# Layers 1 and 2 attention: the key tiles of the exponentials added on POOL before the multiplication by ones

## The chip, the cores and the metric

The kernel runs on one core of a Trainium2 chip. The metric is the device time of one execution in microseconds. Engines: PE (TensorE, matmuls), DVE (VectorE), ACT (ScalarE), POOL (GpSimd), SP (SyncE, which issues most DMAs). They run side by side and are ordered by semaphores only.

## What is computed

Four layers of cross attention and feed-forward over 8 batches of 100 tokens with 512 features; each sublayer adds to the residual x. Only the attention of layers 1 and 2 is touched. Both have 16 heads of 32 features, queries from the 100 tokens, keys and values from 361 context rows:

```
x = x + _L1_xattn_ref(_layernorm(x), ctx_2048, mask_BxS2_ik0, ...)
x = x + _L2_xattn_ref(_layernorm(x), ctx_2048, ...)
# layer 2
scores = jnp.einsum('bhsd,bhtd->bhst', Q, K) * scale
attn = jax.nn.softmax(scores, axis=-1)
ctx = jnp.einsum('bhst,bhtd->bhsd', attn, V)
# layer 1
scores = jnp.clip(scores, -50.0, 50.0)
scores = jnp.where(attend, scores, -10000.0)
scores = jnp.clip(scores, -50.0, 50.0)
probs = jax.nn.softmax(scores, axis=-1)
probs = probs / (probs.sum(axis=-1, keepdims=True) + 1e-08)
ctx = jnp.einsum('bhst,bhtd->bhsd', probs, v)
```

The softmax needs, for each head and token, the sum of the exponentials over the 361 keys. The kernel applies it after the product with the values.

## The kernel before

`Attention` is the attention of layer 2 (buffers named l2x), `BoundedAttention` that of layer 1 (l1x), `LinearAttention` that of layer 3, which has no softmax. A layer is worked in 8 batches b, each in 4 units m of 4 heads (`GROUP`); the unit's number is i = 4b + m. The 361 keys lie on the partitions in three tiles of 128, 128 and 105 rows (`KEY_TILES`). `batches` writes out batch 0, then a hardware loop of two turns over batches 1 to 4, two per turn, then batches 5, 6 and 7. While batch b is attended, the keys (four products `pe_keys`) and values (three products `pe_values`) of batch b + 1 are made; the last batch has none of these.

Each engine runs its own list in order; the lists are written out by hand.

Layer 2, PE, unit i (`pe_batch`): scores of unit i + 1 (L2102), the output of unit i - 1 (`pe_output`, L2085), keys of the next batch, the transposes of unit i's exponentials (L2068, into banks 4 to 6, after a wait for o of unit i - 1), and for m < 3 values of the next batch. DVE (`dve_batch`): for unit i + 1 the maximum of two heads (L2150), its shift (L2154), and again for the other two; then `dve_output` of unit i - 1, which takes the reciprocal of the total (L2187) and multiplies (L2192, the buffer o); the low part of the keys (L1858), for m = 2 the low part of the queries (L2002), the copy of the third turned tile (L2175), the low part of the output (L2197), values (L1864). ACT (`act_batch`): exponentials of unit i + 1 (L2109), high part of the output (L2145), high part of the keys (L1852), copy of two turned tiles (L2138), and for m = 1 the high part of the context of batch b + 2 (L1810).

Layer 1 has the keys on the partitions from the start and needs no transposes. PE, unit i: keys, scores of unit i + 1 (L2290), values, output of unit i (L2273). DVE: low part of the keys (L1858), clipping (L2332), values (L1864), for m = 2 queries (L2002), low part of the output before (L2340), then four steps of the normalization (L2359 to L2366, the last is o). ACT: high part of the keys, exponentials of unit i + 1 (L2302), for m = 3 a sum of magnitudes for the next sublayer (L2237), high part of the output (L2322).

The output of a unit is 24 matmuls in both layers: 3 key tiles times 4 heads with the values as weights, and the same 12 with a block of ones as weights, which gives the total of the exponentials on the 32 rows of each head. Each of these f32 matmuls leaves two records in the trace. In layer 2 the ones come first and have a semaphore of their own (`total_units`); in layer 1 they come last.

POOL's list in these layers is short (L1778): the low parts of the weight slabs (`split_weight`, L1770) and of the contexts (`split_context`, L1802). In the batches it holds only the split of the context of batch b + 2, and in batch 0 three weight splits behind it.

## Time and profile before

| | us |
|---|---|
| median of 3 runs | 2395.26 (2393.09 to 2398.01) |
| the profiled execution | 2396.35 |
| its span in the trace | 2394.5 |
| PE busy | 2101.5 (88%), 14719 instructions |
| weight load (PEld) busy | 1693.1 (71%) |
| DVE busy | 1086.1 (45%) |
| ACT busy | 911.3 (38%) |
| POOL busy | 495.7 (21%), 358 instructions |
| chain that ended last | PE 65%, DMA 11%, DVE 10%, ACT 7%, issue 5%, POOL 1% |

The mean granted clock of TensorE over the span is 0.932 of full speed. Busy shares are means over the whole span; the loops of layer 1 and layer 2 lie at about 821 to 1069 us and 1263 to 1521 us. A row of the trace in order of time gives the start from the span's start, the duration, the engine, the line and operation, what it writes and reads, the count of merged instructions, and in brackets how long the engine was idle before it and what is held to have released it.

### The profile page before, as it was taken

To read this page: it belongs to the slowest core of one execution; us is meant where nothing else is said; L and a number is where in the kernel's file an instruction comes from. 1 tells how busy PE (TensorE), PEld (TensorE's weight loads), DVE (VectorE), ACT (ScalarE), POOL (GpSimd) and SP (SyncE) were. 2 spreads that over 40 slices of the span, in tenths; PEclk is the share of its full clock that TensorE was granted. 3 is DMA by queue.
4 is the path that set the end of the run, shared out by engine and by line. 5 is a ranking of instruction groups with operands and counts; after the bars stand their busy time and mean duration, and the time that the engine had idled before them with its cause. 6 is when DMAs were issued, how large, how long until landed. Compare 5 with 4: busy or idle time off the path is not lost.

```text
span 2394.5 us, 39229 instructions
## 1 busy us (share of the span) xinstructions
PE 2101.5 (88%) x14719; PEld 1693.1 (71%) x14719; DVE 1086.1 (45%) x2401; ACT 911.3 (38%) x1738; POOL 495.7 (21%) x358
## 2 busy tenths in 40 slices
PE   6989999896996888987978999889987999979997
PEld 5976666686445777775566777789986999945554
DVE  4447667565114255558825666422332555511111
ACT  3346556433222344455645454332233322222221
POOL 2233232232231211100031110033322111013322
PEclk7889999998997899978989999899999999989998
DMA  3110010127224121122020000021121100379995
GB/s 107 58 39 26 13 38 1 54 66 278 74 84 129 43 88 45 49 86 111 20 65 23 26 25 2 27 75 57 45 75 43 35 25 13 110 244 311 324 317 152
DMA packets 90860, 203.68 MB, mean 85 GB/s; under 512 B 9198, under 2 KB 14418, under 8 KB 88594
## 3 DMA queue, kind: packets, MB, share of 16 engines
q1 hardware_dynamic: 80562, 174.82, 22.4%
q0 software_dynamic: 10144, 26.75, 4.2%
q8 instruction: 104, 1.70, 0.3%
q14 instruction: 50, 0.41, 0.1%
HBM read 183.84 MB, written 19.53 MB: 85 GB/s over the span
## 4 chain that ended last, share of the span: by engine, by line
PE 65%; DMA 11%; DVE 10%; ACT 7%; issue 5%; POOL 1%; SPq 1%; ACTq 0%; DVEq 0%; POOLq 0%
PE psum L106 15%; PE psum L107 13%; PE psum L109 13%; DMA l3f_sum_dram<-l3f_y,l3f_rows 8%; PE psum L887 3%; PE psum L3376 2%; PE psum L2608 2%; PE psum L3346 2%; PE psum L2068 1%; PE psum L913 1%; PE psum L2273 1%; PE psum L1528 1%; DVE l2x_highest L2150 1%; PE psum L3362 1%; DVE ln_stats L145 1%
## 5 line engine op out<-in xcount | busy, mean ns | idle before, releaser
L1528 PE MATMUL psum<-l3f_gate_up,l3f_x_turned 128*128 128x352 f32 x496 | 154.2, 464 | 0.8 <-ACT l3f_x_turned L1587 0.8
L1528 PEld LDWEIGHTS psum<-l3f_gate_up,l3f_x_turned 128*128 128x128 f32 x496 | 93.0, 193 | 48.1 <-issue 1.7
L3135 POOL TENSOR_TENSOR l0x_w_lo<-l0x_w_raw,l0x_w_hi 128x512 fp32r<-128x512 f32 x52 | 71.8, 1398 | 152.0 <-ACT l0x_w_hi L3388 127.5
L2109 ACT ACTIVATE l2x_probs<-psum,l2x_shift 100x361 f32<-100x361 f32 x128 | 65.0, 559 | 98.2 <-DVE l2x_shift L2154 97.0
L3490 ACT ACTIVATE l0x_probs<-l0x_probs,l0x_lowest 100x361 f32<-100x361 f32 x128 | 75.1, 588 | 59.8 <-DVE l0x_lowest L3654 59.6
L106 PE MATMUL psum<-xn_hi,l2f_w_gu_hi 128*128 128x400 f32 x256 | 89.7, 350 | 8.8 <-ACT l2f_silu L588 4.9
L1802 POOL TENSOR_TENSOR l2x_ctx_lo<-l2x_ctx_raw,l2x_ctx_hi 128x1448 fp32r<-128x1448 f32 x8 | 26.3, 3289 | 339.8 <-ACT l2x_ctx_hi L1810 339.7
L107 PE MATMUL psum<-xn_lo,l2f_w_gu_hi 128*128 128x400 f32 x256 | 88.8, 347 | 0.0
L1503 POOL DMA_INDIRECT l3f_sum_dram<-l3f_y,l3f_rows x31 | 49.2, 1587 | 183.3 <-DMA l3f_sum_dram<-l3f_y,l3f_rows 143.6
L1554 PE MATMUL psum<-l3f_down,l3f_h_turned 128*128 128x512 f32 x186 | 85.1, 593 | 0.9 <-DVE l3f_h_turned L1619 0.9
L443 POOL TENSOR_TENSOR l2f_w_gu_lo<-l2f_raw_gu,l2f_w_gu_hi 128x512 fp32r<-128x512 f32 x32 | 43.0, 1353 | 203.6 <-ACT l2f_w_gu_hi L458 203.6
L1613 DVE TENSOR_TENSOR l3f_h<-l3f_silu,psum 128x352 f32<-128x352 f32 x31 | 16.2, 521 | 151.7 <-ACT l3f_silu L1600 120.4
L2302 ACT ACTIVATE ln_squares<-l1x_clipped,l1x_key_shift,l1x_key_scale 128x400 f32<-128x400 f32 (+1 forms) x96 | 62.3, 712 | 54.1 <-DVE l1x_clipped L2332 54.1
L887 PE MATMUL psum<-l0f_weights,l0f_x_turned 128*128 x160 | 75.2, 614 | 1.2 <-ACT l0f_x_turned L1029 0.8
L3376 PE MATMUL psum<-ln_squares,l0x_l_turned 128*128 128x400 f32 (+1 forms) x192 | 73.1, 516 | 0.9 <-ACT ln_squares L3499 0.9
L3654 DVE CUSTOM_DVE_ANT_0 l0x_probs<-psum,l0x_outside 100x361 f32<-100x361 f32 x128 | 62.6, 529 | 24.0 <-PE psum L3346 21.7
L641 DVE TENSOR_TENSOR l2f_h<-l2f_silu,psum 128x800 f32<-128x800 f32 x16 | 15.8, 988 | 125.7 <-PE psum L109 116.2
L3362 PEld LDWEIGHTS psum<-identity,l0x_probs 100*128 100x128 f32 (+1 forms) x384 | 38.0, 153 | 44.8 <-DVE l0x_probs L3665 20.3
L109 PE MATMUL psum<-xn_hi,l2f_w_gu_lo 128*128 128x400 f32 x256 | 69.3, 347 | 0.0
L2642 ACT ACTIVATE ln_squares<-psum 64x64 f32<-64x64 f32 x128 | 28.0, 218 | 105.9 <-PE psum L2608 103.5
L106 PE MATMUL psum<-l1x_w_hi,l1x_ctx_hi 128*128 128x512 f32 (+1 forms) x96 | 45.5, 474 | 25.5 <-DVE l1x_k_lo L1858 17.9
L3362 PE MATMUL psum<-identity,l0x_probs 100*128 100x100 f32 (+1 forms) x384 | 50.1, 265 | 19.9 <-DVE l0x_probs L3665 12.8
(533 smaller groups left out, 6181.1 us busy)
## 6 DMA issues: line engine op xcount, KB each, us to landing
l3f_gate_up<-in_slabs_dram SPq DMA_DIRECT2D x31, 1280.0 KB, 7.8
l3f_down<-in_slabs_dram SPq DMA_DIRECT2D x31, 512.0 KB
l0x_w_raw<-in_slabs_dram SPq DMA_DIRECT2D x52, 256.0 KB, 2.8
l0f_weights<-in_slabs_dram SPq DMA_DIRECT2D x8, 1536.0 KB
l1x_piece<-in_bit_w_dram SPq DMA_DIRECT2D x8, 1024.0 KB, 4.8
l1f_raw<-in_bit_w_dram SPq DMA_DIRECT2D x8, 1024.0 KB, 9.0
l2f_raw_gu<-in_slabs_dram SPq DMA_DIRECT2D x32, 256.0 KB, 2.6
l3f_down<-in_slabs_dram SPq DMA_DIRECT2D x31, 192.0 KB
```

The source lines that it names most:

```text
L106: pe.matmul(outs[i], weight_hi, moving[i][0], start=first, stop=False)
L107: pe.matmul(outs[i], weight_hi, moving[i][1], start=False, stop=False)
L109: mm = pe.matmul(outs[i], weight_lo, moving[i][0], start=False, stop=last)
L887: mm = pe.matmul(c.psum[:, t % 2, :], self.x_turned[:, t % 2, k, :], self.weights[:, bass.DynSlice(expert, 1), k * 512:(k + 1) * 512].rear ...
L1528: mm = pe.matmul(c.psum[:, bank + x, 0:self.INNER], self.x_turned[:, t % 2, k, :], self.gate_up[:, q, at:at + self.INNER], start=k == 0, s ...
L1554: mm = pe.matmul(c.psum[:, 6 + t % 2, :], self.h_turned[0:z - a, t % 2, k, :], self.down[0:z - a, q, k, :], start=k == 0, stop=k == 2)
L2109: act.activation(self.probs[:, m % 2, g, :], c.psum[0:S, g, 0:C], ACT.Exp, bias=self.shift[:, g:g + 1], scale=self.SCALE).then_inc(self.s( ...
L3135: pool.tensor_tensor(self.w_lo[:, place, :], self.w_raw[:, n % 3, :], self.w_hi[:, place, :], ALU.subtract).then_inc(self.s("w_split"), 1)
L3362: mm = pe.transpose(c.psum[0:z - a, 4 + t, g * S:(g + 1) * S], self.probs[:, g, a:z], c.identity[0:S, 0:S])
L3376: mm = pe.matmul(c.psum[:, 6, 0:4 * S], self.l_turned[0:z - a, q, t, :], turned[0:z - a, t, :], start=t == 0, stop=t == 2)
L3490: act.activation(self.probs[:, g, :], self.probs[:, g, :], ACT.Exp, bias=self.lowest[:, g:g + 1], scale=-1.0, accum_out=self.total[:, g:g ...
L3654: dve.tensor_tensor_reduce(self.probs[:, g, :], c.psum[0:S, g, 0:C], self.outside[:, q, :], -self.SCALE, 3.0e38, ALU.add, ALU.min, self.lo ...
```

## The change

In both layers POOL first adds the three key tiles of the exponentials of a unit into one tile `summed` of 128 x 400 (two buffers in turn): tile 0 plus tile 1, then tile 2 on its 105 rows. PE multiplies that one tile by ones: 4 matmuls instead of 12, each over all 128 rows, after a new wait for POOL (`summed`). They now stand behind the 12 matmuls of the values in both layers. In layer 2 `total_units` is gone: DVE's reciprocal waits for `pv_units`, the end of the whole output. On POOL the sum of each unit is put into the loop over m; the split of the context of batch b + 2 moves from the start of the batch to behind the sum of m = 1, and in batch 0 the weight splits 12 to 15 are spread over the four units, each behind the sum. In layer 1 the tile takes the place of a spacer; in layer 2 it is an added buffer. Layer 3 has an empty `pool_sum`.

```diff
@@ class Attention
+        self.summed = c.sb(own, n + "_summed", [P, 2, GROUP * S])
@@ def pool
         self.split_context(pool, 1, 1)
-        self.split_weight(pool, 12)
 
         def body(b, q, more, two_more):
-            if two_more:
-                self.split_context(pool, b + 2, q)
-            if isinstance(b, int) and b == 0:
-                for i in range(13, 16):
-                    self.split_weight(pool, i)
+            for m in range(KD):
+                self.pool_sum(c, pool, b, m)
+                if isinstance(b, int) and b == 0:
+                    self.split_weight(pool, 12 + m)
+                if m == 1 and two_more:
+                    self.split_context(pool, b + 2, q)
         batches(pool, body)
+
+    def pool_add(self, c, pool, i, m, x):
+
+        n = KEY_TILES[2][1] - KEY_TILES[2][0]
+        wait(pool, self.s("pv_units"), i - 1)
+        pool.tensor_tensor(self.summed[:, m % 2, :], x[:, 0, :], x[:, 1, :], ALU.add).then_inc(self.s("sum_steps"), 1)
+        pool.wait_ge(self.s("sum_steps"), i + 1)
+        pool.tensor_tensor(self.summed[0:n, m % 2, :], self.summed[0:n, m % 2, :], x[0:n, 2, :], ALU.add).then_inc(
+            self.s("summed"), 1)
+
+    def pool_sum(self, c, pool, b, m):
+        i = b * 4 + m
+        pool.wait_ge(self.s("turned_01"), i + 1)
+        pool.wait_ge(self.s("turned_2"), i + 1)
+        self.pool_add(c, pool, i, m, self.turned(c))
@@ def pe_output
-        for x in range(2):
-            for t, (a, z) in enumerate(KEY_TILES):
-                for g in range(GROUP):
-                    head = slice((m * GROUP + g) * HD, (m * GROUP + g + 1) * HD)
-                    mm = pe.matmul(c.psum[g * HD:(g + 1) * HD, 4 + m % 2 if x else 6, 400:400 + S],
-                                   self.v[0:z - a, q, t, head] if x else c.ones[0:z - a, 0:HD],
-                                   turned[0:z - a, t, g * S:(g + 1) * S], start=t == 0, stop=t == 2)
-            if x == 0:
-                mm.then_inc(self.s("total_units"), 1)
+        for t, (a, z) in enumerate(KEY_TILES):
+            for g in range(GROUP):
+                head = slice((m * GROUP + g) * HD, (m * GROUP + g + 1) * HD)
+                pe.matmul(c.psum[g * HD:(g + 1) * HD, 4 + m % 2, 400:400 + S], self.v[0:z - a, q, t, head],
+                          turned[0:z - a, t, g * S:(g + 1) * S], start=t == 0, stop=t == 2)
+        pe.wait_ge(self.s("summed"), i + 1)
+        for g in range(GROUP):
+            mm = pe.matmul(c.psum[g * HD:(g + 1) * HD, 6, 400:400 + S], c.ones[:, 0:HD],
+                           self.summed[:, m % 2, g * S:(g + 1) * S], start=True, stop=True)
         mm.then_inc(self.s("pv_units"), 1)
@@ def dve_output
-        dve.wait_ge(self.s("total_units"), i + 1)
+        dve.wait_ge(self.s("pv_units"), i + 1)
         wait(dve, self.s("o"), i)
         dve.reciprocal(self.inverse[:, :], c.psum[:, 6, 400:400 + S]).then_inc(self.s("inverses"), 1)
         dve.wait_ge(self.s("inverses"), i + 1)
-        dve.wait_ge(self.s("pv_units"), i + 1)
@@ class BoundedAttention
-        c.sb(own, n + "_rest_of_w_raw", [P, self.RAW * 512 - 2 * KD * S - 3 * GROUP * S - 4 * S])
+        self.summed = c.sb(own, n + "_summed", [P, 2, GROUP * S])
+
+    def pool_sum(self, c, pool, b, m):
+        i = b * 4 + m
+        pool.wait_ge(self.s("exps"), i * 3 + 3)
+        self.pool_add(c, pool, i, m, self.exps(c, m))
@@ def pe_batch
+            pe.wait_ge(self.s("summed"), i + 1)
+            for g in range(GROUP):
+                mm = pe.matmul(c.psum[g * HD:(g + 1) * HD, 6, at + S:at + 2 * S], c.ones[:, 0:HD],
+                               self.summed[:, m % 2, g * S:(g + 1) * S], start=True, stop=True)
             mm.then_inc(self.s("pv_units"), 1)
```

## Rows read from the trace of the kernel before

**Rows 1.** Busy time by stage (PE, PEld, DVE, ACT, POOL; clock, DMA share, GB/s).

```profile
850.00:1040.00 190.00, 169.47 (x2464) 139.96 (x2463) 105.45 (x237) 85.87 (x142) 19.11 (x7) 0.92 0.16 55
1285.00:1485.00 200.00, 187.53 (x2319) 151.15 (x2319) 129.21 (x250) 100.46 (x189) 22.84 (x9) 1.00 0.06 21
```

**Rows 2.** PE's waits, layer 2, then layer 1: total us, times, longest.

```profile
PE psum L2068 <- ACT l2x_probs L2109: 12.0, 13, 2.0
...
PE psum L106 <- DVE l1x_k_lo L1858: 17.9, 20, 3.2
```

**Rows 3.** POOL: a group of 128x400 (count, total us, mean ns); dependent steps in time.

```profile
L3636 POOL TENSOR_TENSOR l0x_ql_lo<-l0x_q_latent,l0x_ql_hi 128x400 fp32r<-128x400 f32 x21 | 23.6, 1125 | 73.6 <-ACT l0x_ql_hi L3478 56.4 <-ACT l0x_qr_hi L3478 16.7
...
L3636 POOL TENSOR_TENSOR l0x_ql_lo<-xn,l0x_ql_hi 128x400 fp32r<-128x400 f32 x7 | 7.3, 1045 | 35.1 <-ACT l0x_qr_hi L3478 19.6 <-ACT l0x_ql_hi L3478 15.5
...
234.64 1.12 POOL L3195 TENSOR_SCALAR l0x_outside<-l0x_distance 100x361 f32<-100x361 f32 x1
235.85 0.97 POOL L3197 TENSOR_TENSOR l0x_outside<-l0x_outside,ln_squares 100x361 f32<-100x361 f32 x1
```

**Rows 4.** Order of time, layer 2, m = 0 of a batch in the loop.

```profile
1333.41 0.84 ACT L2138 ACTIVATE ln_squares<-psum 128x800 f32<-128x800 f32 x1 [0.69 <-PE psum L2068]
...
1334.30 0.72 PE L2085 MATMUL psum<-ln_squares,ones 128*32 128x100 f32 x24 [0.25 <-ACT ln_squares L2138]
...
1334.84 0.70 PE L2085 MATMUL psum<-ln_squares,l2x_v 128*32 128x100 f32 x24
...
1335.47 0.43 PE L106 MATMUL psum<-l2x_ctx_hi,l2x_w_hi 128*128 128x362 f32 x1
...
1337.67 0.30 PE L2068 MATMUL psum<-identity,l2x_probs 100*128 100x100 f32 x1
```

**Rows 5.** Order of time, layer 2, end of m = 1 and m = 2.

```profile
1347.87 0.84 ACT L2138 ACTIVATE ln_squares<-psum 128x800 f32<-128x800 f32 x1 [0.70 <-PE psum L2068]
...
1348.61 1.40 ACT L1810 ACTIVATE l2x_ctx_hi<-l2x_ctx_raw 128x1448 fp32r<-128x1448 f32 x1
...
1350.09 3.29 POOL L1802 TENSOR_TENSOR l2x_ctx_lo<-l2x_ctx_raw,l2x_ctx_hi 128x1448 fp32r<-128x1448 f32 x1 [29.08 <-ACT l2x_ctx_hi L1810]
...
1352.65 0.75 DVE L2154 TENSOR_SCALAR l2x_shift<-l2x_highest 100x2 f32<-100x2 f32 x1
...
1355.26 0.26 DVE L2192 TENSOR_TENSOR l2x_o<-psum,l2x_inverse 128x100 f32<-128x100 f32 x1
...
1355.86 1.27 PE L2068 MATMUL psum<-identity,l2x_probs 100*128 100x100 f32 x12 [0.92 <-ACT l2x_probs L2109]
```

**Rows 6.** Order of time, layer 2, last batch, m = 2 and m = 3.

```profile
1505.39 0.84 ACT L2138 ACTIVATE ln_squares<-psum 128x800 f32<-128x800 f32 x1 [1.75 <-PE psum L2068]
...
1508.61 0.78 DVE L2187 RECIPROCAL l2x_inverse<-psum 128x100 f32<-128x100 f32 x1
...
1511.33 0.84 ACT L2138 ACTIVATE ln_squares<-psum 128x800 f32<-128x800 f32 x1 [1.33 <-PE psum L2068]
...
1513.52 0.78 DVE L2187 RECIPROCAL l2x_inverse<-psum 128x100 f32<-128x100 f32 x1 [1.44 <-PE psum L2085]
1514.57 0.26 DVE L2192 TENSOR_TENSOR l2x_o<-psum,l2x_inverse 128x100 f32<-128x100 f32 x1 [0.27 <-PE psum L2085]
```

**Rows 7.** Order of time, layer 1, m = 1 and m = 2 in the loop.

```profile
906.07 0.42 DVE L2340 TENSOR_TENSOR xn_lo<-l1x_o,xn_hi 128x100 f32 x1
...
911.72 1.95 ACT L2302 ACTIVATE ln_squares<-l1x_clipped,l1x_key_shift,l1x_key_scale 128x400 f32<-128x400 f32 x3 [1.17 <-DVE l1x_clipped L2332]
...
913.74 0.57 DVE L2002 TENSOR_TENSOR l1x_qh_lo<-xn,l1x_qh_hi 128x400 fp32r<-128x400 f32 x1
...
914.40 0.25 DVE L2359 TENSOR_SCALAR l1x_weights<-psum 128x100 f32<-128x100 f32 x1
```

**Rows 8.** Busy time in short stretches, columns as in rows 1.

```profile
1339.10:1342.00 2.90, 2.90 (x12) 2.10 (x12) 0.63 (x2) 0.72 (x1) 0.00 (x0) 1.00 0.02 6
861.00:865.00 4.00, 4.00 (x10) 3.17 (x10) 1.09 (x3) 1.95 (x3) 0.00 (x0) 0.50 0.51 217
1496.00:1500.50 4.50, 3.51 (x36) 2.90 (x40) 1.74 (x5) 1.89 (x4) 0.00 (x0) 0.64 0.00 0
```

More of the change, by code:

```diff
@@ L2267, in pe_batch @@
             exps = self.exps(c, m)
-            for x in range(2):
-                for t, (a, z) in enumerate(KEY_TILES):
-                    for g in range(GROUP):
-                        head = slice((m * GROUP + g) * HD, (m * GROUP + g + 1) * HD)
-                        at = m % 2 * 200 + x * S
-                        mm = pe.matmul(c.psum[g * HD:(g + 1) * HD, 6, at:at + S],
-                                       c.ones[0:z - a, 0:HD] if x else self.v[0:z - a, q, t, head],
-                                       exps[0:z - a, t, g * S:(g + 1) * S], start=t == 0, stop=t == 2)
+            at = m % 2 * 200
+            for t, (a, z) in enumerate(KEY_TILES):
+                for g in range(GROUP):
+                    head = slice((m * GROUP + g) * HD, (m * GROUP + g + 1) * HD)
+                    pe.matmul(c.psum[g * HD:(g + 1) * HD, 6, at:at + S], self.v[0:z - a, q, t, head],
+                              exps[0:z - a, t, g * S:(g + 1) * S], start=t == 0, stop=t == 2)
+            pe.wait_ge(self.s("summed"), i + 1)
+            for g in range(GROUP):
+                mm = pe.matmul(c.psum[g * HD:(g + 1) * HD, 6, at + S:at + 2 * S], c.ones[:, 0:HD],
+                               self.summed[:, m % 2, g * S:(g + 1) * S], start=True, stop=True)
             mm.then_inc(self.s("pv_units"), 1)
@@ L2498, in by_value, with pool_sum @@
         return x if len(x.shape) == 3 else x.rearrange("p (n e) -> p n e", n=self.PAIRS)
+    def pool_sum(self, c, pool, b, m):
+        pass
     def own_buffers(self, c, own):
```

## The prediction

> **What bounds the kernel now.** I read the table by stage first, then PE's waits, then the order of time around one unit. A unit is one pass of the inner loop over m, four heads; each layer has 8 batches of 4 units. In the loop of layer 1 PE is busy 169.5 of 190 us, in that of layer 2 187.5 of 200 us at the full granted clock (2.4 GHz), while POOL is busy 19 and 23 us [rows 1]. That looks like a stage bound by PE with a free POOL beside it. But a busy PE only says that less PE work could help if nothing else paces the units. The waits say what does. In layer 2 the transposes (L2068) wait 13 times, 12.0 us in total, up to 2.0 us; these rows name ACT's probs, but the order of time shows that o came last [rows 5]. In layer 1 the values (L106) wait 20 times for DVE's k_lo, 17.9 us in total [rows 2].
>
> So layer 2 is paced by a ring. Scores of unit i+1 end on PE; DVE takes two maxima, two shifts, the reciprocal and o of unit i-1; only then may the transposes of unit i overwrite the banks. Beside those DVE steps PE does the output of unit i-1 (L2085) and a quarter of the next keys. In the unit shown last in [rows 5] o ends at 1355.26 + 0.26 = 1355.52, after PE has run dry, and the transposes start at 1355.86 after 0.92 us of idle. PE work between scores and transposes is thus hidden, and that is exactly where the removed matmuls are.
>
> **What the change removes.** Per unit 12 of 24 matmuls multiply by ones; now 4 do. The trace shows each as two records. The block of 24 ones records starts at 1334.30 and the next block at 1334.84, so it takes 0.54 us; a third of it is 0.18 us [rows 4]. Saved: 0.36 us per unit at the full clock, about 0.67 us at half clock. Over 64 units that is 23 to 26 us of PE work, and the number of PE matmul records should fall by 2 x 8 x 64 = 1024.
>
> In layer 2 I take nothing for it, in the loop: it lengthens the waits before L2068. The one unit without a wait there (m = 0) gets a new wait, below.
>
> **What it adds on POOL.** Two dependent adds per unit over 128x400 and 105x400. The nearest row is POOL's subtraction over 128x400: 1045 ns where nothing disturbs it, 1125 ns in the other group. A dependent POOL step follows 0.09 us after its producer (234.64 + 1.12 to 235.85) [rows 3], and POOL starts 0.08 us after ACT's result (1348.61 + 1.40 to 1350.09) [rows 5]. So from T, the end of ACT's copy of the turned exponentials (L2138), the sum is there for PE after 0.08 + 1.05 + 0.09 + 1.05 + 0.08 = 2.35 us. Bounds: 2.2 us if f32 output is a bit cheaper than the fp32r of the row, 2.6 us with the 1125 ns.
>
> **Layer 2, units with values in between (m = 1, 2, 3).** PE works on values for 3 us after the transposes, then on scores. In [rows 5], T is 1347.87 + 0.84 = 1348.71, the sum would be ready at 1351.1, and PE asks for it after scores and the weighted matmuls at about 1352.0. Hidden; 0 us, with 0.9 us of cover.
>
> **Layer 2, m = 0.** After the last unit of a batch there are no values. T is 1333.41 + 0.84 = 1334.25 and PE reaches the output at 1334.30 [rows 4]. The weighted matmuls run 0.54 us; then PE waits until 1336.6, does the 4 ones matmuls and starts keys at about 1336.9 instead of 1335.47: 1.4 us late. Behind that wait stand keys, transposes and values, so all of it counts. DVE's reciprocal now waits for this too, so o ends about 1.3 us after 1337.0; PE ends its keys later still, at 1339.1 (2.2 us after their start, as from 1335.47 to 1337.67). There are six such places, b = 1 to 6. In some of them L2068 waited for o anyhow, which takes up a part; I take 1.15 us on average: 6.9 us. Bounds 5 to 9.
>
> **Layer 2, m = 2: the moved step.** split_context is moved on POOL behind the sum of m = 1. Before it starts at 1350.09; now at 1348.71 + 2.27 = 1350.98, 0.9 us later [rows 5]. Its own reader, the next batch's keys, has 20 us. But look at DVE: the shift L2154, normally 0.17 us, is issued at 1352.65 and ends at 1353.40, within 0.02 us of the end of POOL's 3.29 us instruction (1353.38) [rows 5]. A DVE operation of this kind stands still until POOL is through, and it is in the ring. With POOL ending 0.9 us later, o and the transposes come 0.9 us later, in five batches; in b = 0 a weight split (1.3 us) is put ahead too, so 2.0 us. Together 6.5 us; bounds 3 to 9. The moved weight splits (13 to 15) have slabs and readers far off: 0.
>
> The Trainium skill, SBUF — State Buffer, section "SBUF: two separate sides", says that VectorE and GpSimd share one port pair as an exclusive lock, held for the whole instruction by whichever came first, and that it concerns VectorE instructions in a two-port mode or with two SBUF inputs. By that rule the shift waits for the whole of POOL's instruction, as the row has it; if it merely shared bandwidth, this item would be near 0.
>
> **Layer 2, last batch.** No keys and values hide anything. Three units have scores between: for one, T = 1505.39 + 0.84 = 1506.23 and the reciprocal began at 1508.61; now it needs 2.35 us, plus 0.4 us for the ones at half clock, so 1509.0, 0.4 us late [rows 6]. The first has less cover; I take 1.5 us for the three. Two units have no scores: T = 1512.17, the reciprocal at 1514.9 instead of 1513.52, o ends at 1516.0 instead of 1514.83: 1.2 us each [rows 6]. Together 3.9 us. Waits of layer 2: 6.9 + 6.5 + 3.9 = 17.3 us.
>
> **Layer 1.** Exponentials are ready a unit ahead, so PE never waits for the sum in batches 0 to 6 (exps end 911.72 + 1.95 = 913.67, sum at 916.0, output asks at about 918). Of the 0.36 us, m = 0 keeps all, m = 1 about half, since DVE's xn_lo (L2340) must first get past POOL's split (it takes 0.42 us there). m = 2 keeps none: after the values DVE goes L1864, L2002, L2340, L2359 without a pause (L2359 at 914.40) and paces the unit [rows 7]. m = 3 keeps none either, because the path to the next unit runs from its scores through DVE and ACT. Gain: 7 x 0.36 + 7 x 0.17 = 3.7 us. Against it: POOL's adds of m = 3 want to start at 913.75, just when DVE starts L2002 (913.74), which reads two SBUF tensors; one of them is held up, and DVE is the pacer. 0 to 2 us per batch; I take 0.5, 3.5 us for seven. The last batch adds 0.5 us. Layer 1: +0.3 us, bounds -4 to +9.
>
> **TensorE's clock.** This is the uncertain term. In 1496.0 to 1500.5, behind waits of nearly 2 us, the mean granted clock was 0.64; at 861 to 865, behind layer 1's longest wait, it was 0.50, which is 1.2 GHz [rows 2, 8]. In the loop of layer 2, whose idles are 1.0 us at most, it stays at 1.00 [rows 1, 5]. At half clock 10 matmuls of the values take 4.00 us, at full clock 12 take 2.90 us [rows 8]: 0.40 against 0.24 us, so some 4 us of half clock cost 1.6 us. I take 1.5 us per stretch. At m = 2 the idle becomes 0.92 + 0.36 + 0.9 = 2.2 us, six times: 9 us. At m = 0 it is 1.5 to 1.7 us, between the two kinds of row: I take three of six, 4.5 us. The last batch loses what full-clock stretches it has left: 2 us. Together 15.5 us; bounds 0 to 24.
>
> **Sum.** 17.3 + 0.3 + 15.5 = 33 us on the profiled execution's 2396.35 us (its span is 2394.5), which is 1.1 us above the median of the runs, 2395.26. So 2428 us.
>
> **Rivals.**
> 1. *The clock stays up.* Same waits, no half-clock stretches: 2395.3 + 17.6 = 2413 us. For it: 1.5 to 2.2 us is little more than the 1.0 us that did no harm. Against: rows 8. Chance 0.22.
> 2. *DVE and POOL hinder each other more.* Each add also catches shifts at m = 0, and in layer 1 L2002 and L2340 lose against both adds (2 us x 7), which passes on to k_lo and the values; clock at its upper bound. 2428 + 10 + 8 = 2446 us. Chance 0.15.
> 3. *Faster.* One mechanism: PE's own work paces both loops, so that 0.36 us comes off each unit, and the waits at m = 0 and m = 2 are absorbed by the idle time already before L2068 and the values. It decides wherever the added wait is shorter than that idle (0.9 us, rows 5). All layer 1 units would give 28 x 0.36 = 10 us: 2385 us. Against it: at m = 0 the wait of 1.4 us stands where no idle is. Chance 0.09.
> 4. *A wash.* The layer 1 gain in full and waits of layer 2 near their lower bounds (5 + 3 + 3), no clock effect: 2396 us. Chance 0.08.
> That the change does less than it says I give nothing: the removed records can be counted.
>
> The forecast has 0.46. The range takes in rivals 1 and most of 2 and the bounds of the terms: 2402 to 2446. About 0.2% (4.8 us) is what a measurement of this kernel can tell from no change: faster 0.09, same 0.09, slower 0.82.
>
> **What would show it.** PE's waits in layer 2 should have a new entry at the ones matmuls, released by POOL, about 1.6 us at m = 0. The L2068 wait at m = 2 should grow from 0.9 to about 2.2 us with L2154 ending where POOL's split ends. The adds should take 1.05 us. The granted clock of the layer 2 loop should fall from 1.00 to about 0.9. Layer 1's loop should keep its length within a few us. Wrong would be: adds well above or below 1.05 us, a clock that stays at 1.00, or a layer 1 that gives the full 10 us.

## The result, and the profile after

After the change the kernel takes 2423.3 us (median of 4 runs, 2414.4 to 2424.6), beside 2394.8 us of the kernel before in the same job: ratio 1.0107, 95% interval 1.0084 to 1.0131. It is slower by 28.5 us by the medians, and by 20 to 31 us by the ratio's interval; the forecast was 2428 us, in a range of 2402 to 2446. Where a run is set beside after below, the medians of two jobs are compared, which can be off by some us.

The line of busy times on the page of after:

```profile
PE 2092.5 (86%) x13695; PEld 1676.7 (69%) x13695; DVE 1095.1 (45%) x2401; ACT 910.1 (38%) x1738; POOL 633.6 (26%) x486
```

14719 less 13695 is 1024 matmul records: the change does what it says. PE is busy 9 us less and POOL 138 us more, over a span of 2420.7 us that is 26.2 us longer. The table of busy time by stage, columns as in [rows 1], for the stretch from the first o of layer 2 to the last o of its batch 6, and from there to its last o; first the kernel before, then after:

```profile
1280.21:1496.47 216.26, 202.00 (x2499) 162.11 (x2497) 139.13 (x271) 109.90 (x206) 23.61 (x9) 1.00 0.06 20
1496.47:1520.62 24.15, 17.29 (x264) 14.49 (x264) 11.09 (x24) 8.79 (x17) 0.00 (x0) 0.66 0.01 1
```

```profile
1272.30:1519.62 247.32, 210.18 (x2065) 167.12 (x2064) 146.72 (x271) 110.38 (x206) 79.45 (x63) 0.92 0.05 17
1519.62:1549.62 30.00, 18.37 (x200) 13.84 (x200) 12.65 (x25) 8.50 (x16) 8.24 (x8) 0.51 0.00 1
```

PE has 434 fewer records in the loop and is busy 8 us longer: at the same work a lower clock (0.92 for 1.00) shows as more busy time. Layer 2 grew by 31.1 us in seven batches and by 5.85 in the last. The waits of PE in after:

```profile
PE psum L2084 <- ACT l2x_probs L2125: 22.6, 19, 3.2
PE psum L106 <- DVE l1x_k_lo L1874: 21.8, 21, 3.5
...
PE psum L2104 <- POOL l2x_summed L1802: 14.1, 11, 1.5
...
PE psum L2296 <- POOL l1x_summed L1802: 9.1, 5, 2.8
PE psum L2084 <- DVE l2x_o L2207: 6.4, 6, 1.4
```

The wait before the transposes (L2084, L2068 before) has two rows in both kernels, one for ACT's probs and one for DVE's o. Before they were 12.0 us [rows 2] and

```profile
PE psum L2068 <- DVE l2x_o L2192: 4.1, 7, 1.0
```

16.1 us together, and now they are 29.0 us. There are two new rows with POOL. The place m = 0, in order of time, as in [rows 4]:

```profile
1333.52 0.72 PE L2100 MATMUL psum<-ln_squares,l2x_v 128*32 128x100 f32 x24 [0.25 <-ACT ln_squares L2154]
1333.54 1.03 POOL L1800 TENSOR_TENSOR l2x_summed<-ln_squares 128x400 f32<-128x400 f32 x1 [7.31 <-ACT ln_squares L2154]
...
1334.65 1.02 POOL L1802 TENSOR_TENSOR l2x_summed<-l2x_summed,ln_squares 105x400 f32<-105x400 f32 x1
...
1335.73 0.56 PE L2104 MATMUL psum<-l2x_summed,ones 128*32 128x100 f32 x8 [1.49 <-POOL l2x_summed L1802]
1336.22 0.67 PE L106 MATMUL psum<-l2x_ctx_hi,l2x_w_hi 128*128 128x362 f32 x1
...
1336.36 0.78 DVE L2203 RECIPROCAL l2x_inverse<-psum 128x100 f32<-128x100 f32 x1 [0.66 <-PE psum L2104]
...
1339.62 0.60 PE L2084 MATMUL psum<-identity,l2x_probs 100*128 100x100 f32 x5
```

PE stands 1.49 us for POOL's second add, and then the keys take 3.40 us (1336.22 to 1339.62), where before they took 2.20 us. And m = 2, as in [rows 5]:

```profile
1352.92 3.29 POOL L1818 TENSOR_TENSOR l2x_ctx_lo<-l2x_ctx_raw,l2x_ctx_hi 128x1448 fp32r<-128x1448 f32 x1
...
1354.64 1.59 DVE L2170 TENSOR_SCALAR l2x_shift<-l2x_highest 100x2 f32<-100x2 f32 x1
...
1358.60 1.41 PE L2084 MATMUL psum<-identity,l2x_probs 100*128 100x100 f32 x12 [2.05 <-ACT l2x_probs L2125]
```

DVE's shift ends at 1356.23, POOL's split at 1356.21. It lost 0.75 - 0.17 = 0.58 us before and loses 1.42 now; PE's idle went from 0.92 to 2.05 us. What the clock did in and behind these places:

```profile
1336.30:1339.00 2.70, 2.70 (x9) 2.70 (x10) 1.04 (x2) 0.74 (x3) 0.00 (x0) 0.50 0.00 0
1339.20:1340.20 1.00, 1.00 (x11) 0.97 (x10) 0.00 (x0) 0.38 (x1) 0.00 (x0) 1.00 0.00 0
1354.10:1356.40 2.30, 2.30 (x27) 1.99 (x16) 2.17 (x3) 0.13 (x1) 2.12 (x1) 1.00 0.00 0
1359.20:1362.50 3.30, 3.30 (x14) 2.46 (x13) 1.77 (x4) 1.29 (x3) 1.42 (x2) 0.56 0.12 44
```

**A ledger by units.** DVE's o is made once per unit. I took its start for all 32 units of a layer from the order of time of both traces; a step is the time from one o to the next. Sums of the differences of the steps, after less before, layer 2:

| step that ends at | what lies in it | us |
|---|---|---|
| o of m = 1, seven batches | the shift behind the later split | 6.0 |
| o of m = 2 | values behind the longer wait at m = 2 | 8.7 |
| o of m = 3 and of m = 0 | the wait for the sum at m = 0, and what follows it | 16.3 |
| last batch | | 5.9 |
| sum | | 36.9 |

In layer 1 the first o to the last took 232.8 us before and 227.4 after: 5.4 us less. The profiled executions differ by 26.1 us, so some 5 us lie outside: the first o of layer 1 comes 2.5 us earlier in after, and from the last o of layer 2 to the end of the span it takes 2.8 us less. Where nothing was changed, the steps of layer 2 repeat from kernel to kernel within some 0.1 us up to batch 6, and so do those of layer 1 to m = 1, 2 and 3. They tell far more than the run's total. The steps of layer 1 to m = 0 don't repeat so well: four kernels with the same layer 1 differ there by up to 2.1 us in one step.

### The profile page after: what moved, and what is told of

Its sections match the earlier page's. It is cut to its first block and busy times, and to the rows that moved or that the text cites. A ratio compares the mean times of both kernels' runs of the same rounds, so it can differ in the third digit from the quotient of the medians.

```text
span 2420.7 us, 37391 instructions
## 1 busy us (share of the span) xinstructions
PE 2092.5 (86%) x13695; PEld 1676.7 (69%) x13695; DVE 1095.1 (45%) x2401; ACT 910.1 (38%) x1738; POOL 633.6 (26%) x486
## 5 line engine op out<-in xcount | busy, mean ns | idle before, releaser
L1800 POOL TENSOR_TENSOR l2x_summed<-ln_squares 128x400 f32<-128x400 f32 x32 | 33.3, 1042 | 223.4 <-ACT ln_squares L2154 223.4
L1613 DVE TENSOR_TENSOR l3f_h<-l3f_silu,psum 128x352 f32<-128x352 f32 x31 | 16.1, 521 | 152.6 <-ACT l3f_silu L1600 152.6
L1800 POOL TENSOR_TENSOR l1x_summed<-ln_squares 128x400 f32<-128x400 f32 x32 | 38.3, 1197 | 127.9 <-ACT ln_squares L2324 127.9
L2084 PE MATMUL psum<-identity,l2x_probs 100*128 100x100 f32 (+1 forms) x384 | 46.0, 276 | 29.0 <-ACT l2x_probs L2125 22.6
```

What stands on the lines that cost most here:

```text
L1800: pool.tensor_tensor(self.summed[:, m % 2, :], x[:, 0, :], x[:, 1, :], ALU.add).then_inc(self.s("sum_steps"), 1)
```

## The experiments

All are timed against the kernel before in the same job; its medians there were 2394.2, 2395.7, 2394.8 and 2396.6 us. "Layer 2" is first o to last o, 240.4 us in the kernel before.

**1. Each layer alone.** Two kernels, of which each has the change in one layer and the other layer as before. The diff is that of layer 1 alone; the flag chooses the form of PE's output and POOL's order.

```diff
 class Attention:
+    SUMS = False
 class BoundedAttention(Attention):
+    SUMS = True
```

> The change in layer 1 alone; layer 2 is the kernel before. In the traces the 32 units of layer 1 took 5.4 us less after the change than before it (first o to last o 227.4 against 232.8 us), though my sum had +0.3 us. Theory: this is a real gain of PE's shorter units, so the run is 5 us under before, about 2390 us (ratio 0.998), and its layer 1 loop is 5 to 7 us shorter. Rival 1: my term was right and the one trace is an accident: 2395 us, ratio 1.000. Rival 2: 2.2 us of the 5.4 are a stall of PE on its own sequencer that happened once in the trace of before (923 us, 4.3 us), so only some 3 us are the change: 2392 us, ratio 0.9987. Layer 2 should be as before in each case: its L2068 waits, its clock at 1.00.

> The change in layer 2 alone; layer 1 as before. Theory: the two layers add up. After is 28.5 us over before; with layer 1 giving 5.4 us back, layer 2 alone costs 34 us, so 2429 us (ratio 1.014). If layer 1 gave nothing: 2423 us (1.012). By the term of my prediction (17.3 us of waits, 15.5 us of clock) 2428 us. First o to last o of layer 2: 277 us against 240.4 before, as in the trace of after.

Layer 1 alone: 2388.2 us, ratio 0.9976 (0.9964 to 0.9988), layer 1 in 227.6 us. Layer 2 alone: 2430.9 us, ratio 1.0154 (1.0138 to 1.0170), layer 2 in 277.2 us. The layers add up to what after shows, within what the runs tell (-6.0 and +36.8 make +30.8; after has +28.5), and layer 1's gain is real.

**2. No wait at m = 0.** In layer 2 the unit m = 3 keeps its 12 ones matmuls, and POOL doesn't add for it.

```diff
+        if m == 3:
+            for t, (a, z) in enumerate(KEY_TILES):
+                for g in range(GROUP):
+                    pe.matmul(c.psum[g * HD:(g + 1) * HD, 6, 400:400 + S], c.ones[0:z - a, 0:HD],
+                              turned[0:z - a, t, g * S:(g + 1) * S], start=t == 0, stop=t == 2)
...
-        pe.wait_ge(self.s("summed"), i + 1)
+        if m < 3:
+            pe.wait_ge(self.s("summed"), b * 3 + m + 1)
```

> After, but in layer 2 the unit m = 3 (whose output is multiplied at m = 0 of the next batch, where PE has no values to hide the sum) takes its total from 12 ones matmuls as before, and POOL does not add for it. No wait on POOL is left at m = 0. Theory: each such place cost 1.5 us of wait and, because PE's idle lets the clock fall, 1.4 us of half-clock work behind it; with the last batch about 7 times 2.9 = 20 us come back: 2403 us. By my prediction's prices (6.9 us of waits, 4.5 of clock, 2.4 of the last batch) 2409 us. Rival, the clock stays low anyway because the wait at m = 2 alone pulls it down: only the waits come back, 2414 us. The waits at m = 2 (about 2.05 us before the transposes) stay in all three.

2404.8 us, ratio 1.0046 (1.0028 to 1.0064): 18.5 us less than after. The steps to the o of m = 3 and of m = 0 are back to those of before within 0.06 us in seven batches, though the units m = 0, 1 and 2 still have 8 matmuls less each: the saved matmuls give layer 2 nothing there. The steps to m = 2 tell something new: +1.42, -0.08, +1.68, -0.08, +1.44, +1.51. The wait at m = 2 was left alone (PE's idle is 1.98 to 2.08 us in batches 1 to 5), and yet two of six half-clock stretches went. The transposes of batches 1 and 2 show it: the same twelve records, behind the same idle, at the full clock and at half.

```profile
1323.48 1.27 PE L2086 MATMUL psum<-identity,l2x_probs 100*128 100x100 f32 x12 [1.98 <-ACT l2x_probs L2133]
1356.55 2.27 PE L2086 MATMUL psum<-identity,l2x_probs 100*128 100x100 f32 x12 [2.00 <-ACT l2x_probs L2133]
```

**3. The waits without the idle.** PE fills them with matmuls that nobody reads, 32 at m = 0 and 40 at m = 2.

```diff
+        if m == 3:
+            for x in range(8):
+                for g in range(GROUP):
+                    pe.matmul(c.psum[g * HD:(g + 1) * HD, 6, 400:400 + S], c.ones[:, 0:HD],
+                              turned[:, x % 2, g * S:(g + 1) * S], start=True, stop=True)
         pe.wait_ge(self.s("summed"), i + 1)
...
+            if m == 2:
+                for x in range(10):
+                    for g in range(GROUP):
+                        pe.matmul(c.psum[g * HD:(g + 1) * HD, 4 + m % 2, 400:400 + S], c.ones[:, 0:HD],
+                                  self.turned(c)[:, x % 2, g * S:(g + 1) * S], start=True, stop=True)
             wait(pe, self.s("turned_01"), i)
```

> After, with idle matmuls added in layer 2 whose results nobody reads: 32 behind the weighted matmuls of unit m = 3 (about 1.45 us at full clock, the length of the wait on POOL) and 40 ahead of the transposes of m = 2 (1.8 us, the wait there is 2.05 us). All waits of the change stay; only PE is not idle in them. Theory: the clock stays near 1.00 in the loop of layer 2 and the cost of the half-clock stretches goes, twice 1.35 us in each of some 6 batches: 16 us less than after, 2407 us. My prediction's term was 15.5 us, less 2 for the last batch: 2410 us. Rival 1, the clock costs nothing because other engines pace the units anyway: 2423 us. Rival 2, the waits themselves have other causes and grow by the added work: above 2423 us, up to 2430 (some 0.3 us at each of 14 places and more at half clock).

2413.7 us, ratio 1.0069 (1.0047 to 1.0092), 9.6 us less than after, where the theory had 16. Busy time in layer 2, first o to the last o of batch 6, and the largest new wait:

```profile
1272.50:1508.20 235.70, 216.60 (x3073) 175.33 (x3072) 146.71 (x270) 110.32 (x206) 79.68 (x63) 0.99 0.06 19
```

```profile
1366.62 0.63 PE L2128 MATMUL psum<-l2x_k_hi,l2x_qh_hi 32*100 32x362 f32 x4 [3.15 <-issue]
```

More work is done in less time: 216.6 us of PE in 235.7 us, at 0.99. So the clock's part is real, and rival 1 of the prediction is out. One step to m = 3 (of batch 2) grew by 4.74 us instead of some 0.7. That is the stall of 3.15 us in the second fence, in which PE waited for nothing that the profile shows, with half-clock work behind it. It stands at the first matmuls of batch 3, where the loop's second turn begins, which is where the stall of experiment 9 stands in layer 1. Without it the loop would have been 15.7 us shorter than that of after. The other steps to m = 3 and m = 0 now show the bare price of the wait at m = 0: about 7.7 us over seven batches, when the stalled step is put at 0.64, and 6.9 of it at the starts of batches 1 to 6.

**4. The adds without a reader.** The kernel before, plus POOL's adds in batches 0 to 6 of layer 2, whose sums nobody reads; the split behind the adds of m = 1, as in the change and in the diff, or ahead of them (the two steps exchanged). In both, ACT's and DVE's copies also wait until POOL has read the tiles that they overwrite.

```diff
+                    if more:
+                        self.pool_sum(c, pool, b, m)
...
+                    if m == 1 and two_more:
+                        self.split_context(pool, b + 2, q)
```

> The kernel before, with POOL's adds put into layer 2 (batches 0 to 6) and split_context behind the adds of m = 1, as in the change, but PE multiplies by ones as before and reads no sum; nothing waits for the adds on PE. Its output is the reference's. Theory: only the late split costs: 6.0 us of delay at m = 2 and 8.7 us of half-clock work behind it; the adds themselves catch no DVE step of the ring for long: 2394 + 15 = 2409 us. Rival 1, the adds' own use of the port counts: more than 2415 us. Rival 2, POOL's work costs nothing as long as PE doesn't wait for it: 2394 us.

> The same, but split_context ahead of the adds of m = 1, where the kernel before has it. 64 adds less the last batch's are still made on POOL. Theory: as the split again ends when it did, nothing is late; the adds of m = 1 run behind it, from 1353.4 to 1355.5, beside DVE's second shift (0.17 us) and its o, and may hold the shift up by up to 0.9 us in some batches: 2394 to 2398 us. Rival 1, POOL's adds hinder DVE by themselves: 2409 us as in the run before. If this and the run before are equal, the place of the split isn't the cause.

Late: 2405.5 us, 1.0039 (1.0024 to 1.0054). Early: 2397.3 us, 0.9998 (0.9987 to 1.0010). In the early one the layer 2 steps of m = 1 are within 0.02 us of before from batch 1 on, and the seven batches together are 0.4 us longer. The 28 sums on POOL cost next to nothing; the place of the split does. The late one has the 6.0 us of delay (+1.83, then +0.82 five times) but only three half-clock stretches at m = 2, not six. PE still had its 12 ones matmuls, and its idle there was 1.64 to 1.67 us in batches 1 to 5 instead of 1.99 to 2.07.

**5. The split in pieces.** Four subtractions of 128x362 in place of one of 128x1448: spread over three units of after, and back to back in the kernel with layer 1's change alone.

```diff
-        pool.tensor_tensor(self.ctx_lo[:, q, :, :], self.ctx_raw[:, :, :], self.ctx_hi[:, q, :, :], ...
+        for k in pieces:
+            if k == KD - 1:
+                pool.wait_ge(self.s("ctx_pieces"), b * 3 + 3)
+            pool.tensor_tensor(self.ctx_lo[:, q, k, :], self.ctx_raw[:, k, :], self.ctx_hi[:, q, k, :], ...
...
-                if m == 1 and two_more:
-                    self.split_context(pool, b + 2, q)
+                if m and two_more:
+                    self.split_context(pool, b + 2, q, ((), (0,), (1, 2), (3,))[m])
```

> After, but POOL's split_context (128x1448, 3.29 us) is cut into four subtractions of 128x362, one behind the sum of m = 1, two behind that of m = 2, one behind that of m = 3, so that no DVE step can stand behind more than about 0.8 to 1.7 us of it, and POOL is free early in each unit. Theory: the moved split cost layer 2 6.0 us (the o of m = 1 late by 0.82 us in five batches, 1.85 in the first) and 8.7 us of half-clock work behind the longer wait before the transposes of m = 2. Both go, and the 0.58 us that the shift lost in the kernel before goes too, six times: 18 us less than after, 2405 us. Rival 1: the delay goes but the clock at m = 2 stays low: 2414 us. Rival 2: it isn't the length of POOL's instruction that holds DVE up; the pieces hinder it as much in other units: 2423 us.

> A version meant to be the fastest: the change in layer 1 alone, layer 2's arithmetic as before, and split_context cut into four subtractions of 128x362 everywhere in layers 1 to 3. The change in layer 1 alone gave 2388.2 us. Theory: in layer 2 the shift that stood 0.58 us behind POOL's instruction is let through between two pieces, some 0.5 us in each of six batches, 3 us; in layer 1 the xn_lo step that lost 0.4 us per batch wins some too: 2384 us (0.996). Rival: other units of the same batch take the slack back, or the pieces catch other DVE steps: 2388 us (0.9975).

Spread: 2426.5 us, ratio 1.0131 (1.0112 to 1.0150), a clear miss. At m = 1 and m = 2 it did what was expected (steps -0.55 and +0.08 to +0.52), but I had moved the last piece behind the sum of m = 3, and the keys of the next batch read it. From PE's rows in order of time, at m = 0:

```profile
1338.90 0.56 PE L2107 MATMUL psum<-l2x_summed,ones 128*32 128x100 f32 x8 [1.49 <-POOL l2x_summed L1802]
1339.98 0.66 PE L106 MATMUL psum<-l2x_ctx_hi,l2x_w_hi 128*128 128x362 f32 x1 [0.52 <-POOL l2x_ctx_lo L1821]
```

Layer 1 took 237.0 us instead of 227.4 besides. The back-to-back kernel shows a part of why: 2389.3 us, ratio 0.9972 (0.9962 to 0.9983), no better than layer 1's change alone. DVE and POOL in it, in layer 2 and then in layer 1:

```profile
1350.68 0.27 DVE L2182 TENSOR_SCALAR l2x_shift<-l2x_highest 100x2 f32<-100x2 f32 x1
```

```profile
908.48 0.98 DVE L2376 TENSOR_TENSOR xn_lo<-l1x_o,xn_hi 128x100 f32 x1
```

```profile
905.48 3.86 POOL L1830 TENSOR_TENSOR l1x_ctx_lo<-l1x_ctx_raw,l1x_ctx_hi 128x362 fp32r<-128x362 f32 x4 [3.81 <-ACT l1x_ctx_hi L1838]
```

In layer 2 the shift now takes 0.27 us, not 0.75, and layer 2 is 2.2 us shorter than in the kernel before. In layer 1 xn_lo ends only when the last piece does (909.46 and 909.34): four pieces take 3.86 us instead of 3.31, and DVE did not get in between them. The step to m = 1 is 0.5 us longer than with layer 1's change alone, in batches 1 to 5, which makes 2.7 of the 4.2 us that layer 1 takes more than there.

**6. Two and two.** The same cut in layer 2 alone, two pieces behind the sum of m = 1 and two behind that of m = 2.

```diff
+                if two_more and self.PIECES and m in (1, 2):
+                    self.split_context(pool, b + 2, q, (2 * m - 2, 2 * m - 1))
+                if two_more and not self.PIECES and m == 1:
+                    self.split_context(pool, b + 2, q)
```

> After, with layer 2's split_context in four subtractions, two behind the sum of m = 1 and two behind that of m = 2, so that all are done before the keys of the next batch read them (in the run with the last one behind the sum of m = 3, those keys waited up to 1.9 us for it, six times, and gave the gain back). Layers 1 and 3 split in one instruction as in after, since cutting it cost layer 1 some 5 us. Theory: as in that run the o of m = 1 comes 0.55 us earlier than in the kernel before instead of 0.82 us later, and of the 8.7 us of half-clock work at m = 2 only about 1.5 are left; at m = 0 the cost stays as in after (16.3 us). 9.5 + 7 us less than after: 2407 us. Rival: the second pair hinders the shifts of m = 3 in turn, so half comes back there: 2415 us. If it stays at 2423 us, the place of the split isn't what costs at m = 2.

2404.3 us, ratio 1.0043 (1.0030 to 1.0057): 19 us less than after. Steps of m = 1 are 0.55 us shorter than before, from batch 1 to 5. Busy time of the loop and two of its seven stops at m = 0, at the start of batches 3 and 4:

```profile
1273.68:1499.08 225.40, 194.59 (x2065) 153.86 (x2064) 139.98 (x271) 110.28 (x206) 82.36 (x81) 0.99 0.06 19
```

```profile
1364.64 0.56 PE L2114 MATMUL psum<-l2x_summed,ones 128*32 128x100 f32 x8 [1.49 <-POOL l2x_summed L1805]
...
1399.57 0.38 PE L2114 MATMUL psum<-l2x_summed,ones 128*32 128x100 f32 x8 [1.49 <-POOL l2x_summed L1805]
```

The wait for POOL at m = 0 is 1.49 us in all seven, as in after. At the starts of batches 1 to 6 the clock fell behind one of the six stops, that of batch 3, whose eight records take 0.56 us (half clock) instead of 0.38; behind the other five the granted clock is 1.00 for the next 5 us. In after it is 0.50 from 1 to 3 us behind all six: in five the eight records themselves take 0.54 to 0.56 us, at the start of batch 6 the fall came about 1 us later. The kernel with layer 2's change alone repeats after here: the fall at all six, and every step of layer 2 within 0.05 us. At the seventh stop, into the last batch, the clock fell in both kernels, and within 3 us also in experiment 7, where the wait is 0.22 us, so it says nothing of this wait.

The steps of m = 3 and m = 0 cost 9.2 us instead of 16.3. Nothing was changed at m = 0; what was shortened is the idle at m = 2, some 12 us earlier (0.4 to 0.8 us in batches 1 to 6 instead of 2.0 in five of them; in batch 0 it is still 1.85 us, and the stop behind it kept the clock all the same). So what is lost to the clock at one place depends on other places.

The first kernel of experiment 5 has that shorter idle too (0.4 to 0.7 us): behind its stops at m = 0 the eight records took 0.38 us in five of seven, but PE then waits again for POOL's last piece, and the clock fell behind that wait in some of them. The idle right ahead of the stop, before the transposes of m = 3, doesn't tell the cases apart: it was 1.20 and 0.41 us where the clock fell, 0.71 to 1.00 where it didn't, and 0.4 to 1.0 in after, where it always fell. What decides a single case is left open.

**7. A shorter wait.** In layer 2 POOL adds only tiles 0 and 1; PE multiplies the sum and tile 2.

```diff
+        for g in range(GROUP):
+            pe.matmul(c.psum[g * HD:(g + 1) * HD, 6, 400:400 + S], c.ones[0:n, 0:HD],
+                      turned[0:n, 2, g * S:(g + 1) * S], start=True, stop=False)
         pe.wait_ge(self.s("summed"), i + 1)
```

> After, but in layer 2 POOL makes one add (tiles 0 and 1) and PE multiplies the sum and tile 2 by ones, 8 matmuls of 12. The sum is there 1.13 us earlier. This changes the size of the wait at m = 0: ready at T + 1.2 us, PE there at T + 0.05 + 0.54 + 0.18 us, so 0.4 us of wait instead of 1.5; the split of m = 1 starts at T + 1.4, as in the kernel before. Theory: a wait of 0.4 us costs 0.4 us and leaves the clock at 1.00, and m = 2 is as before: layer 2 costs some 3 us more than before and layer 1 gives its 6 back: 2392 us. Rival 1, in proportion (a quarter of the wait brings a quarter of its cost, clock too, and m = 2 half of its): 2400 us. Rival 2, any wait on POOL at that place lets the clock fall: 2404 us.

2396.4 us, ratio 1.0003 (0.9992 to 1.0013). One stop at m = 0:

```profile
1363.49 0.38 PE L2110 MATMUL psum<-l2x_summed,ones 128*32 128x100 f32 x8 [0.22 <-POOL l2x_summed L1811]
```

A wait of 0.22 us costs 0.3 us per batch and no clock (0.99 in the loop); m = 1 is as before from batch 1 on, and the place of the split with it. Layer 2 takes 6.6 us more, 2.1 of it in batch 0, where the weight split still stands ahead of the context's, and 2.5 in the last. The total lies 4 us above the theory. Rivals 1 and 2 are out for the loop, where batches 1 to 6 cost 1.9 us.

**8. The fastest version**, and **9. a longer program.** The first: layer 1's change in batches 0 to 6 only, layer 2 with the split in four pieces. The second: layer 1's change, with 8 matmuls of 2 columns per unit.

```diff
+            if not last:
+                pe.wait_ge(self.s("summed"), i + 1)
+            for t, (a, z) in enumerate(KEY_TILES if last else ()):    # the 12 ones matmuls
```

```diff
+            for x in range(2):
+                for g in range(GROUP):
+                    pe.matmul(c.psum[g * HD:(g + 1) * HD, 6, at + S:at + S + 2], c.ones[:, 0:HD],
+                              exps[:, x, g * S:g * S + 2], start=True, stop=True)
```

> A version meant to be the fastest: the change in batches 0 to 6 of layer 1 alone (its last batch keeps 12 ones matmuls and no adds), layer 2's arithmetic as before with split_context in four subtractions, layers 1 and 3 with the split in one. The change in layer 1 alone gave 2388.2 us. Theory: the pieces in layer 2 give 2.3 us (first o to last o 238.2 against 240.4 us in the run that had them), the last batch of layer 1 gives its 1.4 us back: 2384.5 us (0.9956). Rival: both are within what stalls and the clock of the last batches take back: 2388 us (0.9975).

> The change in layer 1 alone, with 8 narrow matmuls (2 columns each, results overwritten) added per unit of layer 1 ahead of the wait for the sum. PE's program is thereby as long as in the kernel before, but the added matmuls take little time (about 0.1 to 0.25 us per unit by the 0.02 to 0.05 us that two records lie apart). The four kernels with layer 1's PE program as before all show PE idle for 4.3 to 4.7 us, waiting for nothing that the trace shows, at the first matmul of batch 3 (about 922 us), where the loop's second turn begins; the kernels with the shorter program show none. Theory A, the length of PE's program in the loop brings the stall: it is back at batch 3, first o to last o of layer 1 is 227.6 + 2.2 to 3 for the stall + up to 4 for the added matmuls, 230 to 234 us, and the run is 2391 to 2395 us. Theory B, the stall depends on something else that the change shifts (timing, other engines): no stall, 227.6 to 231 us, run 2388 to 2391 us.

The first: 2387.5 us, ratio 0.9965 (0.9951 to 0.9978), the lowest of all, but not to be told apart from layer 1's change alone. Layer 2 took 237.6 us (2.8 less than before), and layer 1's last batch was back to that of the kernel before, 1.4 us less than with the change, as expected; layer 1 took 228.6 us all the same, since the step to m = 0 of batch 1 was 1.2 us shorter than before, and not 4.1 as in after.

The second was to explain a row. In the kernel before, at the start of batch 3, in layer 1:

```profile
923.03 0.66 PE L106 MATMUL psum<-l1x_ctx_hi,l1x_w_hi 128*128 128x362 f32 x1 [4.32 <-issue]
```

The three other kernels with layer 1's PE program as before have it too (4.58 to 4.73 us), and none with the changed one has it (0.30 us at most). With the program's length put back (14719 records again) the row reads

```profile
922.04 0.42 PE L106 MATMUL psum<-l1x_ctx_hi,l1x_w_hi 128*128 128x362 f32 x1 [0.30 <-issue]
```

and layer 1 took 228.6 us, the run 2392.0 us (0.9987, 0.9975 to 0.9998). So the number of matmuls alone doesn't bring the stall; theory A falls, and what does is left open. One candidate stays untested, the fetching of instructions: the page's instruction queue (q8) moved 104 packets in the kernel before and 101 to 104 in the three others with the stall, 92 with layer 1's change alone, and only 95 here. In experiment 3 it moved 104 again, and there the second turn of layer 2's loop had a stall.

## Why the prediction was right, and where it was off

**The ring.** "In layer 2 I take nothing for it": shown by experiment 2. Batch 6 has no split there, and with 8 matmuls less in three of its units its four steps together are 0.08 us shorter. The prediction's reading that o, and not ACT's probs, lets the transposes go is borne out too: in the kernel before the 20 waits end 0.24 to 0.34 us behind o's end, while the probs had ended 0.2 to 1.8 us ahead (5.3 in one).

**The adds.** I had 1.05 us each, 2.35 us from T to PE. They took 1.04 us in layer 2 and 1.20 on average in layer 1, and PE went on 2.19 us after POOL's start (1333.54 to 1335.73), where I had 2.27. The groups on the page:

```profile
L1800 POOL TENSOR_TENSOR l1x_summed<-ln_squares 128x400 f32<-128x400 f32 x32 | 38.3, 1197 | 127.9 <-ACT ln_squares L2324 127.9
...
L1800 POOL TENSOR_TENSOR l2x_summed<-ln_squares 128x400 f32<-128x400 f32 x32 | 33.3, 1042 | 223.4 <-ACT ln_squares L2154 223.4
```

**Layer 2, m = 0, the wait.** 6.9 us forecast for the starts of batches 1 to 6; experiment 3 puts the bare wait there at 6.9 us.

**Layer 2, m = 2.** 6.5 us forecast, 6.0 measured; the shift stood until POOL was through, as in [rows 5], and the first batch's 2.0 us came as 1.85. The Trainium skill, SBUF — State Buffer, section "SBUF: two separate sides", has VectorE and GpSimd share an exclusive port, held for a whole instruction by whichever came first. By that rule the shift waits for the rest of POOL's instruction, and the trace agrees (1.59 us for 0.17); for another pair of operations it doesn't, below.

**The last batch** (3.9 + 2 for the clock) was summed over five units, the first of them the o of m = 3 of batch 6. Those five steps cost 5.9 + 0.8 = 6.7 us. No run parts the waits from the clock there.

**The clock: the term that was off.** At m = 2 I had 9 us, and 8.7 came. At m = 0 I took "three of six", 4.5 us, for an idle of 1.5 us between the two kinds of row that I had; it fell behind all six. The steps to m = 3 and m = 0 cost 15.5 us there, and less the bare 6.9 that leaves 8.6 us for the clock. The mistake was to price each stop by itself. Experiments 2 and 6 show that the stops are coupled: with the one at m = 0 taken away, m = 2 lost the clock in four of six batches; with the one at m = 2 shortened, m = 0 lost it in one of six; with both, in six of six and six of six. So the 9 us for m = 2 met 8.7 partly by luck: they were worked out as if that stop alone brought them. Layer 2 came to 36.9 us where the terms had 17.3 + 15.5 = 32.8.

**Layer 1: the sign.** I had +0.3 us; it gave 5.4. Five steps of that sum failed:
- "m = 3 keeps none": its step is 0.22 us shorter in most batches; m = 1 gives 0.24 us, more than the 0.17 taken.
- The collision with L2002 (3.5 us) cost DVE nothing. DVE and POOL in after, in order of time:

```profile
910.52 0.56 DVE L2018 TENSOR_TENSOR l1x_qh_lo<-xn,l1x_qh_hi 128x400 fp32r<-128x400 f32 x1
```

```profile
910.49 1.68 POOL L1800 TENSOR_TENSOR l1x_summed<-ln_squares 128x400 f32<-128x400 f32 x1 [4.87 <-ACT ln_squares L2324]
```

  DVE keeps its 0.56 us and POOL's add grows by 0.63; POOL was the one held up, though its record starts first, and nobody waited for it. In all seven batches it went so, with L2018 recorded 0.01 to 0.2 us behind the add. By the rule of the Trainium skill cited above DVE should have stood for POOL's whole add; the measurement decides.
- "PE never waits for the sum in batches 0 to 6" is wrong for batch 0, where POOL's splits stand ahead of the sum. PE waited 2.77 us there:

```profile
842.80 3.32 POOL L1818 TENSOR_TENSOR l1x_ctx_lo<-l1x_ctx_raw,l1x_ctx_hi 128x1448 fp32r<-128x1448 f32 x1
...
846.08 1.83 POOL L1800 TENSOR_TENSOR l1x_summed<-ln_squares 128x400 f32<-128x400 f32 x1
...
849.07 0.38 PE L2296 MATMUL psum<-l1x_summed,ones 128*32 128x100 f32 x8 [2.77 <-POOL l1x_summed L1802]
```

  Two steps grew by 4.0 us, and the next one, to m = 0 of batch 1, was 4.1 shorter: it held PE's longest wait for k_lo (3.24 us at 857 to 861 us in the kernel before), so the delay ahead of it was absorbed here. In other kernels with about the same delay this step was only 1.2 to 2.8 us shorter.
- The stall of 4.3 us (experiment 9) was in the trace of before, and I had no term for it. The step that holds it is 2.2 us shorter in after, of the 5.4 in all, and 1.1 to 2.4 us shorter in the other kernels without the stall; the clock differs in that step too.
- TensorE's clock had no term in layer 1. Behind the wait for k_lo at m = 0 it is down for a longer or a shorter time, also where layer 1 is the same. The step to m = 0 of batch 5 took 12.30 us in the kernel before, 11.20 in the kernel with layer 2's change alone and 10.82 in after; the first two run the same layer 1:

```profile
985.69:997.99 12.30, 9.62 (x107) 7.64 (x106) 4.55 (x10) 5.22 (x9) 0.00 (x0) 0.72 0.26 87
```

```profile
986.49:997.69 11.20, 8.51 (x107) 6.89 (x106) 4.55 (x10) 5.22 (x9) 0.00 (x0) 0.85 0.27 95
```

  So of the 1.48 us that after gained in this step, 1.1 can be the clock alone. The gain of layer 1 itself is real (232.8 to 234.7 us in the four kernels with it as before, 227.4 to 229.8 in the eight with the change and the split in one instruction), but how much of it is saved matmuls, clock and stall no experiment parts.

The last batch of layer 1 lost 1.4 us, not 0.5. The total came out 5 us under the forecast: layer 2 4 us worse, layer 1 nearly 6 us better, and another 3 to 5 us better outside both, that no experiment addresses. That the number came so near is thus in part luck, since these misses cancel.

## What to carry to other kernels

Work that is taken off the busiest engine pays only in steps that this engine sets; where it runs beside a chain of another engine, its removal just lengthens an idle. Before giving work to a free engine, look at the one place in the loop where nothing hides the handover, and at what else that engine does: here one 3.3 us instruction per batch, moved by 0.9 us, came to 14.7 us beside the wait at m = 0 (6.0 of delay, 8.7 of clock) and to 10 us without that wait (experiment 4), while adds that nobody waits for cost next to nothing. Price idle times of TensorE together, not one by one, and try a hand-over of half the work: one add with 0.2 us of wait cost 0.3 us per batch, where two adds with 1.5 us of wait cost 2.3.

## What was unexpected of the hardware

The same stop of 1.49 us let TensorE's granted clock fall from 1.00 to 0.50 (2.4 to 1.2 GHz) in six of six batches in one kernel and in one of six in another, in which the idle some 12 us before it was shorter. A stop of 2.0 us kept the full clock in two of six batches when the other stop was gone. DVE and POOL didn't hinder each other alike: a DVE shift that began 1.7 us after POOL's split stood until its end (1.59 us for 0.17), while a DVE subtraction of two SBUF tiles that began 0.03 us after a POOL add kept its 0.56 us and the add was stretched, 1.68 us for 1.05. Four POOL instructions back to back held xn_lo up to the end of the last. And TensorE stood 4.3 to 4.7 us at the start of the loop's second turn in layer 1, in four kernels of four with the program as before, for no reason that the trace names; it isn't there in any kernel with the changed program.
